# Strided pixel tiles and a late-first tap order in a ShuffleNet-style block

## The diff under test

The pixels of a part are dealt out differently: partition p holds 4 consecutive pixels of part 0 (tiles 0 to 3), or 3 of part 1 (tiles 4 to 6), which are contiguous in HBM and in SBUF. Tile t of a part then holds every fourth (third) pixel, so the transposed tile is written to xT, and s is read for the second convolution, with that stride. The second convolution waits for the late taps of the following chunk at tile 4, where it waited at tile 6. VectorE runs all late taps of a step before the early ones, where it alternated between them. Two of the first chunk's loads are cut elsewhere.

```diff
-FIRST_PARTS = [(0, 1), (1, 2), (2, 3), (3, 5), (5, TILES)]
+FIRST_PARTS = [(0, 1), (1, 2), (2, 4), (4, 5), (5, TILES)]
...
-    x_c = x.rearrange("(t p) c -> p t c", p=P)
-    out_c = out.rearrange("(t p) c -> p t c", p=P)
+    x_rows = x.rearrange("(i r) c -> i r c", r=CHUNK)
+    out_rows = out.rearrange("(i r) c -> i r c", r=CHUNK)
+
+    def part_rows(rows, chunk, part):
+
+        lo, hi = PARTS[part]
+        return rows[bass.ds(chunk, 1), lo * P:hi * P, :].rearrange("i (p t) c -> p (i t) c", p=P)
+
+    def pixels_of(t):
+
+        lo, hi = next(p for p in PARTS if p[0] <= t < p[1])
+        first = lo * P + t - lo
+        return first, first + (P - 1) * (hi - lo) + 1, hi - lo
...
-                sp.dma_start(x_sb[:, slot, lo:hi], x_c[:, bass.ds((loop * RING + i) * TILES + lo, hi - lo), :])\
+                sp.dma_start(x_sb[:, slot, lo:hi], part_rows(x_rows, loop * RING + i, part))\
...
-                sp.dma_start(out_c[:, bass.ds(first + lo, hi - lo), :], x_sb[:, slot, lo:hi])\
+                sp.dma_start(part_rows(out_rows, loop * RING + i, part), x_sb[:, slot, lo:hi])\
...
-                nc.scalar.copy(xT[:, i % RING % 2, :, t * P:(t + 1) * P],
+                first, end, apart = pixels_of(t)
+                nc.scalar.copy(xT[:, i % RING % 2, :, first:end:apart],
...
-                for n in range(EARLY):
-                    for lag, taps in (TAP_LAG + 1, LATE_TAPS), (TAP_LAG, EARLY_TAPS):
-                        if chunk_exists(loop, i, lag) and n < len(taps):
-                            work += [(lag, taps[n], piece) for piece in range(len(tap_pieces((i - lag) % RING, taps[n])))]
+                for lag, taps in (TAP_LAG + 1, LATE_TAPS), (TAP_LAG, EARLY_TAPS):
+                    for k in taps:
+                        if chunk_exists(loop, i, lag):
+                            work += [(lag, k, piece) for piece in range(len(tap_pieces((i - lag) % RING, k)))]
...
-                if t in (0, TILES - 1):
-                    chunks = range(min(RING, j + 1 + (t == TILES - 1)))
+                if t in (0, PARTS[1][0]):
+                    chunks = range(min(RING, j + 1 + (t > 0)))
...
-                at = (i % RING) * CHUNK + t * P
+                at = (i % RING) * CHUNK
+                first, end, apart = pixels_of(t)
...
-                nc.tensor.matmul(o_ps[out_bank(t)], s_sb[:, at:at + P], w2_sb[:, :], start=False, stop=True,
+                nc.tensor.matmul(o_ps[out_bank(t)], s_sb[:, at + first:at + end:apart], w2_sb[:, :], start=False, stop=True,
```

More of the change, by code:

```diff
@@ L229, in _ @@
             for k, (lo, hi) in enumerate(FIRST_PARTS):
-                sp.dma_start(x_sb[:, 0, lo:hi], x_c[:, lo:hi, :]).then_inc(first_loaded[k], 16)
+                part = [t >= PARTS[1][0] for t in range(TILES)][lo]
+                at = PARTS[part][0]
+                sp.dma_start(x_sb[:, 0, lo:hi], part_rows(x_rows, 0, part)[:, lo - at:hi - at]).then_inc(first_loaded[k], 16)
             def load(loop, i, part):
@@ L272, in _ @@
                 sp.wait_ge(out_ready, n + 1)
-                sp.dma_start(out_c[:, n:n + 1, :], x_sb[:, RING - 1, t:t + 1]).then_inc(last_stored[t], 16)
+                part = int(t >= PARTS[1][0])
+                at = t - PARTS[part][0]
+                sp.dma_start(part_rows(out_rows, LOOPS * RING - 1, part)[:, at:at + 1], x_sb[:, RING - 1, t:t + 1])\
+                    .then_inc(last_stored[t], 16)
             for slot in range(RING):
```

## What the kernel has to compute

```python
h = group_conv1x1(x, w1, b1)
h = relu(bn(h, bn1_g, bn1_b, bn1_m, bn1_v))
h = channel_shuffle(h, G)
h = bn(depthwise3x3(h, dw_w, dw_b), bn2_g, bn2_b, bn2_m, bn2_v)
h = bn(h, bn3_g, bn3_b, bn3_m, bn3_v)
h = bn(group_conv1x1(h, w2, b2), bn4_g, bn4_b, bn4_m, bn4_v)
return relu(x + h)
```

## The kernel as it stood

| | before |
|---|---|
| median of 3 runs | 1306.43 us (1304.59 to 1307.88) |
| span of the profiled execution | 1304.3 us |
| TensorE matmul busy | 1285.9 us (99%) |
| TensorE weight load busy | 703.8 us (54%) |
| VectorE busy | 1268.5 us (97%) |
| ScalarE busy | 1201.9 us (92%) |
| data queue q1, share of the 16 DMA engines | 94.0% |
| moved | 411.66 MB, 315 GB/s |

### One profiled run, no edit

The page is one execution under the profiler, slowest core; times in us unless marked ns, Lnnn a source line. Parts: engine busy times, 40 slices in busy tenths (PEclk is TensorE's granted clock), DMA queues, the critical chain, the costliest instruction groups (busy, mean ns, idle before and its releaser), DMA issues.

```text
span 1304.3 us, 23571 instructions
## 1 busy us (share of the span) xinstructions
PE 1285.9 (99%) x6672; PEld 703.8 (54%) x6782; DVE 1268.5 (97%) x1548; ACT 1201.9 (92%) x2171; POOL 9.3 (1%) x15
## 2 busy tenths in 40 slices
PE   7999999999999999999999999999999999999998
PEld 5555555555555555555555555555555555555553
DVE  5999999999999999999999999999999999999997
ACT  6999999999999999999999999999999999999997
POOL 2000000000000000000000000000000000000000
PEclk9999999999999999999999999999999999999999
DMA  9599999999999999999999999999999999999976
GB/s 348 180 322 324 326 322 323 318 318 321 326 328 318 329 307 322 326 321 329 319 323 321 315 324 321 329 318 326 319 314 323 322 329 324 319 324 313 321 271 244
DMA packets 208302, 411.66 MB, mean 316 GB/s; under 512 B 7328, under 2 KB 7456, under 8 KB 208288
## 3 DMA queue, kind: packets, MB, share of 16 engines
q1 hardware_dynamic: 208288, 411.49, 94.0%
HBM read 205.94 MB, written 205.52 MB: 315 GB/s over the span
## 4 chain that ended last, share of the span: by engine, by line
PE 96%; ACT 2%; DVE 1%; issue 1%; DMA 0%; SPq 0%; ACTq 0%
PE ps L548 53%; PE ps L516 26%; PE ps L527 14%; PE ps L546 2%; ACT x_sb L340 1%; ACT ps L330 1%; DMA x_sb<-x 0%; ACT xT L308 0%; DVE s_sb L458 0%; DVE ps L439 0%; ACT s_sb L324 0%; ACT r_sb L316 0%; SPq L230 0%; PE ps L496 0%; PE ps L488 0%
## 5 line engine op out<-in xcount | busy, mean ns | idle before, releaser
L458 DVE SCALAR_TENSOR_TENSOR s_sb<-r_sb,const_sb,s_sb 128x880 f32<-128x880 f32 (+13 forms) x992 | 988.0, 1035 | 5.1 <-ACT s_sb L324 4.9
L548 PE MATMUL ps<-w_sb,s_sb 128*128 128x512 f32 x1568 | 810.4, 599 | 6.3 <-DVE s_sb L458 0.6
L516 PEld LDWEIGHTS ps<-const_sb,x_sb 128*128 128x128 f32 x3136 | 392.0, 142 | 415.3 <-issue 371.6
L340 ACT ACTIVATE x_sb<-ps 128x512 f32<-128x512 f32 x784 | 480.2, 613 | 51.1 <-PE ps L548 38.2
L516 PE MATMUL ps<-const_sb,x_sb 128*128 128x128 f32 x3136 | 474.8, 275 | 8.5 <-DMA x_sb<-x 4.6
L308 ACT COPY xT<-ps 128x512 f32<-128x512 f32 x784 | 468.1, 598 | 9.1 <-PE ps L516 9.1
L439 DVE TENSOR_TENSOR ps<-x_sb,bias_sb 128x512 f32<-128x512 f32 x519 | 359.4, 693 | 17.1 <-ACT x_sb L340 17.1
L548 PEld LDWEIGHTS ps<-w_sb,s_sb 128*128 128x128 f32 x1568 | 257.5, 190 | 86.6 <-issue 73.6
L316 ACT ACTIVATE r_sb<-ps,work_sb 128x448 f32<-128x448 f32 x224 | 162.3, 725 | 37.5 <-PE ps L527 34.5
L527 PE MATMUL ps<-xT,const_sb 128*32 128x448 f32 x1792 | 191.7, 545 | 0.0
L330 ACT COPY ps<-x_sb 128x512 f32<-128x512 f32 x265 | 160.7, 607 | 0.2
(11 more groups left out here) (42 smaller groups left out, 16.0 us busy)
## 6 DMA issues: line engine op xcount, KB each, us to landing
x_sb<-x SPq DMA_DIRECT2D x111, 1024.0 KB, 8.4
out<-x_sb SPq DMA_DIRECT2D x111, 1024.0 KB, 5.2
x_sb<-x SPq DMA_DIRECT2D x111, 768.0 KB, 8.8
out<-x_sb SPq DMA_DIRECT2D x111, 768.0 KB, 7.5
out<-x_sb SPq DMA_DIRECT2D x7, 256.0 KB, 2.4
x_sb<-x SPq DMA_DIRECT2D x2, 512.0 KB, 5.5
x_sb<-x SPq DMA_DIRECT2D x3, 256.0 KB, 3.5
w_sb<-L_conv_w SPq DMA_DIRECT2D x1, 256.0 KB, 8.5
```

Of the source, the lines that this page charges most:

```text
L340: nc.scalar.activation(x_sb[:, i % RING, t], o_ps[out_bank(t)], ACT.Relu).then_inc(out_ready, 1)
L458: nc.vector.scalar_tensor_tensor(dst, rows_of(r_sb, a + dr, b + dr, dc), par[:, tap_column(dr, dc):tap_column(dr, dc) + 1], dst, ALU.mult, ...
L516: last = nc.tensor.transpose(t_ps[t_buffer(i, t)][:, b * P:(b + 1) * P], x_sb[:, i % RING, t, b * P:(b + 1) * P], ident)
L548: nc.tensor.matmul(o_ps[out_bank(t)], s_sb[:, at:at + P], w2_sb[:, :], start=False, stop=True, skip_group_check=True).then_inc(c2_done, 1)
```

## A guess before measuring

With three engines nearly full, VectorE's tap order was to act: some 44 us over 112 steps, less about 14 us of VectorE idle time, leaving 28 to 30; 1306 + 28 = 1334 us, between 1306 and 1390 us.

## On the chip

Change in run time: +12.9%.

The changed kernel takes 1473.97 us (median of 4 runs, 1473.03 to 1474.58) against 1305.51 us for the kernel before in the same runs: a ratio of 1.1288, with a 95% interval of 1.1272 to 1.1304. It is 168 us slower, and lies 84 us above the top of the predicted range.

The account below looks back on a forecast made before the run.

Parts of the forecast that it names:

- the strided read of s: Second convolution's weight read of s: priced by no row, with nothing added to the forecast time.
- the strided xT write: ScalarE's copies to xT: priced by no row; the 598 ns copies may grow about a fifth before ScalarE binds.
- the upper tail: Upper part of the range, to 1390 us: ScalarE binds if its 598 ns copies grow beyond about a fifth.
- the tap order: VectorE's dependent tap pairs: about 0.13 us each, 0.4 a step, some 44 us; about 28 to 30 remain after slack.
- The direction, slower: Whole kernel's time against the kernel before: slower 0.75, same 0.13, faster 0.12.
- The larger pieces in HBM: Loads and stores in larger contiguous pieces: no engine's idle time is put down to a DMA, so they free nothing.
- the earlier wait of the second convolution: Late taps needed at tile 4 instead of 6: met, as they come first and VectorE runs about 3 us ahead.

## Review

### Why the prediction was wrong

**The main cause.** The time grew by 168 us because ScalarE's copy of each transposed tile into xT, now written with a stride of 4 or 3 float32 elements, takes 1037 ns instead of 598, and ScalarE, which had 13.3 us of 200 to spare, became the engine that sets the pace (198.5 of 200 us busy). With that one write made contiguous again and all else kept, the changed kernel took 1360.9 us instead of 1474.0; with the strided read of s made contiguous instead, it still took 1470.2. Counted from one instruction's start to the next, a copy holds ScalarE 0.47 us when contiguous, 0.67 at stride 3 and 0.86 at stride 4. Four tiles of stride 4 and three of stride 3 in each of 112 chunks make that some 240 us more (an estimate from these three numbers, read in the kernel before with and without strides in this write), and ScalarE's busy time rose by 235.6 us.

**The step that failed** is the term for the strided xT write. The prediction called it "priced by no row", put it into the sum at nothing and left it to the upper tail, so that VectorE and the tap order set its time. It was right that no row priced the write, and right that ScalarE's copies could grow by about a fifth before ScalarE binds. But the copies grew by 73% (598 to 1037 ns), and the write was the largest term of the outcome: with all else of the change present it is worth 113.1 us, or 134.2 us when s is read without stride. The direction, slower, came out, but another engine than the one forecast set the time. The range ended at 1390 us, which left room for copies a little over a third longer (84 us of range and some 87 us of ScalarE's steady idle time, over 784 copies, are 0.22 us each). A wider bound could have been set: if one supposed, with no row for it, that a stride might double a copy's time, 784 copies at 598 ns more are 469 us, of which the 102 us that ScalarE was idle in the whole span could be taken off, and the upper end would have lain some 370 us above 1306.

How the copy's time goes with the stride was measured in the kernel before with only the write's stride varied: 591 ns contiguous, 660 at stride 2, 902 at 3, 1123 at 4 and 1126 at 7. The Trainium skill, in "Advanced Engine Details and Errata", section "SBUF Cachelines", says that SBUF has lines of 16 bytes, that an access needs at least two hits on a line to hide the memory's latency, and that going to another line each time costs. The runs agree: two elements of a group (660 ns) are nearly free, one element of a group costs (1123 ns), and a wider distance adds nothing (1126 ns). They do not separate this from a cost that grows up to 16 bytes of distance and then stays flat.

**The tap order** was sized rightly, for the order alone. The prediction gave it 28 us, from a gap of 0.045 us in place of an overlap of 0.09 us at each of three dependent pairs a step (two taps back to back on VectorE, the second adding to the first one's sum), less the slack of VectorE. With the order alone changed, the kernel took 1332.0 us against 1306.1, 25.9 us more, with TensorE waiting for VectorE's seeds; its trace has 3.2 such pairs a step, with a gap of 0.036 us in place of an overlap of 0.08. In the full change this term no longer sets the time, since VectorE has idle time there (1316.9 of 1471.6 us busy).

**The strided read of s**, which the second convolution takes as its weights, was put into the sum at nothing too. It lengthens a weight load from 190 to 291 ns on average. With the xT write contiguous and the new tap order it costs 24.9 us (1360.9 against 1336.0), as TensorE then passes VectorE as the fullest engine. The kernel before, where TensorE is the fullest engine too, took 1306.1 us, so the 1360.9 are 55 us more on that engine's path. With ScalarE binding the read costs 3.8 us (1474.0 against 1470.2).

**The larger pieces in HBM** were held to free nothing that anyone waits for, and that was right. The share of the 16 DMA engines fell from 94.0% to 76.1%, part of it because the span is longer; yet with both strides taken away and the larger pieces kept, the kernel took 1336.0 us, no less than the 1332.0 us of the tap order without them. The prediction also held that the earlier wait of the second convolution, at tile 4, is met. That is so in the steady state, with 0.7 to 2.3 us to spare in that kernel. It binds once, in the last chunk but one, and makes 3.6 of the 4 us; the other 0.8 us arise at the start, where the first transposes wait longer for their pixels.

**The terms do not add.** 25.9, 24.9 and 134.2 us for order, read and write would make 185 us on top of 1306; the change costs 168. Taken one upon another, the steps are 25.9 us for the order, 4.0 for pieces and wait, 134.2 for the write and then only 3.8 for the read, 168 in all. Each loads another engine (VectorE, TensorE, ScalarE), and the slowest of them hides part of the others. The strided write in the old tap order with strides 4 and 3 in every chunk was not run.

### What to carry to other kernels

A better layout for a transfer moves the stride into on-chip accesses: find who pays it, and look at that engine's spare time first. Here a queue that was 94% busy but waited on by nobody was relieved, and an engine with 6.7% to spare received copies that hold it up to 0.4 us longer per tile (0.86 us against 0.47). Where a changed instruction has no row of its price, put a bound on it into the sum and not into the tail, and measure the single instruction at several sizes in one kernel, with a source line for each. Keep an instruction that reads the last one's output away from it: alternating independent work on VectorE was worth 26 us here.

### What the runs showed of the hardware that was not expected

ScalarE's copy of 128x512 float32 from PSUM to SBUF held the engine, from its start to the next instruction's, 0.47 us when its write was contiguous and 0.50, 0.67 and 0.86 us at write strides of 8, 12 and 16 bytes; 28 bytes took no longer than 16 (durations of 1126 against 1123 ns). TensorE's weight loads of 128x128 float32 also lengthen when their source is strided. The two loads of a tile of stride 3, then of stride 4, in the changed kernel with xT contiguous:

```profile
652.34 0.42 PEld L566 LDWEIGHTS ps<-w_sb,s_sb 128*128 128x128 f32 x2
...
658.41 0.55 PEld L566 LDWEIGHTS ps<-w_sb,s_sb 128*128 128x128 f32 x2
```

A pair took 0.30 us contiguous in the kernel before. Loads overlap matmuls, but the longer ones not wholly: from one tile's transposes to the next, tiles without a bias matmul went from 1.30 us to 1.42 at stride 4. On VectorE, a tap that adds to the sum of the tap just before it started 0.036 us after that one's end, while independent neighbours overlapped by 0.08 us.
